# Pairwise products in quarter units between other work, all transposed groups moved by ScalarE

### Which function is being tuned?

```python
e = jnp.stack([tbl_f[ids[:, f]] for f in range(26)], axis=1)      # 2048 x 26 x 128
combined = jnp.concatenate([dense[:, None, :], e], axis=1)         # 2048 x 27 x 128
inter = jnp.einsum('bfd,bgd->bfg', combined, combined)             # 27 x 27 for each sample
z = jnp.concatenate([dense, inter[:, iu, ju]], axis=1)             # 351 pairs above the diagonal
h = jnp.concatenate([z, dense], axis=1)                            # 607 columns
h = jnp.maximum(h @ W_top1 + b_top1, 0.0)                          # 512
h = jnp.maximum(h @ W_top2 + b_top2, 0.0)                          # 256
y = h @ W_top3                                                     # 2048 x 1
```

### What does the change do?

A unit of products (64 matmuls) is cut into four quarters of 16. The quarters of unit 0 alternate with quarters of the second half of layer 2, those of unit 1 with the second tile's transposes, those of unit 2 with halves of the next block's first two selections (in the last block with layer-1 work); unit 3 stays in one piece. In block 0 the first tile's transposes stand among the selections from the fourth on. ScalarE moves all five groups of each tile; VectorE moves none. Splitting the weights stands after the second block's first selections on ScalarE, and after the first block's folds on VectorE. Layer 3 writes PSUM bank 2 instead of 5, and h1 lies ahead of dense_T in memory, so that the loaded weights no longer overlap dense_T.

The waits of the moves, on ScalarE and VectorE, and the order of their work:

```diff
-TR_BANKS = [[7, 4, 7, 4, 7], [6, 7, 6, 7, 6]]
+TR_BANKS = [[7, 4, 7, 4, 7], [7, 6, 7, 6, 7]]
-M3_BANK = 5
+M3_BANK = 2
...
         def moved(t, g):
-            mine, s = (GROUPS_ACT, s_tr_act) if g in GROUPS_ACT else (GROUPS_DVE, s_tr_dve)
-            return s, t * len(mine) + mine.index(g) + 1
+            return t * NG + g + 1
...
# ScalarE
-                    groups_out(0, 0, 2, 4)
+                        if 3 <= j < 3 + NG:
+                            groups_out(0, j - 3)
+                    groups_out(1, 0, 1, 2, 3, 4)
+                    dense_T_out(0)
+                    for j in range(4):
+                        select_out(1, j)
                     split_weights()
                 else:
-                    for j in range(4):
-                        select_out(n, j)
+                    if n >= 2:
+                        for j in range(4):
+                            select_out(n, j)
                     pairs_T_out(n - 1)
...
-                    for m in range(M1):
-                        select_out(n, 4 + m)
-                        h1_out(n - 1, m, M1_BANKS[m])
+                    select_out(n, 4)
+                    h1_out(n - 1, 0, M1_BANKS[0])
+                    select_out(n, 5)
+                    h1_out(n - 1, 1, M1_BANKS[1])
+                    select_out(n, 6)
                     groups_out(2 * n, 0)
+                    h1_out(n - 1, 2, M1_BANKS[2])
+                    select_out(n, 7)
+                    groups_out(2 * n, 1)
+                    h1_out(n - 1, 3, M1_BANKS[3])
+                    groups_out(2 * n, 2)
                     select_out(n, 8)
+                    groups_out(2 * n, 3, 4)
                     for m in range(M2):
                         h2_out(n - 1, m)
-                    groups_out(2 * n, 2)
+                    groups_out(2 * n + 1, 0, 1, 2, 3, 4)
                     y_out(n - 1)
-                    groups_out(2 * n, 4)
-                groups_out(2 * n + 1, 0, 2, 4)
-                dense_T_out(n)
+                    dense_T_out(n)
...
# VectorE
                     for i in range(COLS):
                         fold(n - 1, i)
+                    if n == 1:
+                        split_weights()
                     masks(n, 4, AHEAD)
...
-                groups_out(2 * n, 1, 3)
-                if n == 0:
-                    split_weights()
-                    masks(n, NS)
...
-                groups_out(2 * n + 1, 1)
                 masks(n, NS + 2)
-                groups_out(2 * n + 1, 3)
                 dense_T_rest(n)
```

TensorE:

```diff
+            def gram(n, u, q):
+
+                for j in range(q * UNIT // 4, (q + 1) * UNIT // 4):
...
                 if n == 0:
                     for j in range(NS):
-                        select(n, j)
-                    pe.wait_ge(s_ident, 16)
-                    transposes(0, 0, NG)
+                        select(0, j)
+                        if j == 3:
+                            pe.wait_ge(s_ident, 16)
+                        if 3 <= j < 3 + NG:
+                            transposes(0, j - 3)
                 else:
...
+                    select(n, 6)
+                    transposes(t, 0)
+                    layer1(n - 1, 2)
+                    select(n, 7)
+                    transposes(t, 1)
+                    layer1(n - 1, 3)
+                    transposes(t, 2)
                     select(n, 8)
+                    transposes(t, 3)
+                    transposes(t, 4)
                     layer2(n - 1, 0)
-                    transposes(2 * n, 1, 2)
-                    layer2(n - 1, 1)
-                    transposes(2 * n, 2, 4)
-                    layer3(n - 1)
-                    transposes(2 * n, 4, 5)
-                ahead(n, 0)
-                transposes(2 * n + 1, 0, 1)
-                pe.wait_ge(s_sel_out, NS * (n + 1))
-                wait_in_X(2 * n)
-                gram(n, 0)
-                transposes(2 * n + 1, 1, 3)
-                if n >= 1:
-                    pe.wait_ge(s_y, n)
-                gram(n, 1)
-                transposes(2 * n + 1, 3, 5)
-                ahead(n, 1)
-                wait_in_X(2 * n + 1)
-                gram(n, 2)
-                if n == BLOCKS - 1:
-                    last_dense(n, 0, 2)
-                gram(n, 3)
+                pe.wait_ge(s_sel_out, NS * (n + 1))
+                wait_in_X(t)
+                for q in range(4):
+                    gram(n, 0, q)
+                    if n:
+                        layer2(n - 1, 1, q, q + 1)
+                transposes(t + 1, 0)
+                if n:
+
+                    pe.wait_ge(s_h2, M2 * (n - 1) + 1)
+                gram(n, 1, 0)
+                if n:
+
+                    pe.wait_ge(s_h2, M2 * n)
+                transposes(t + 1, 1)
+                gram(n, 1, 1)
+                transposes(t + 1, 2)
+                gram(n, 1, 2)
+                transposes(t + 1, 3)
+                gram(n, 1, 3)
+                transposes(t + 1, 4)
+                if n:
+                    layer3(n - 1)
+                if more:
+                    select(n + 1, 0, 0, 2)
+                wait_in_X(t + 1)
+                gram(n, 2, 0)
+                if more:
+                    select(n + 1, 0, 1, 2)
+                gram(n, 2, 1)
+                if more:
+                    select(n + 1, 1, 0, 2)
+                gram(n, 2, 2)
+                if more:
+                    select(n + 1, 1, 1, 2)
+                else:
+                    last_dense(n, 0, 1)
+                gram(n, 2, 3)
+                if not more:
+                    last_dense(n, 1, 2)
+                for q in range(4):
+                    gram(n, 3, q)
```

More of the change, by code:

```diff
@@ L32 @@
 assert sorted(GATHERED + [1 + f for f in KEPT]) == list(range(FEATS))
-GROUPS_ACT, GROUPS_DVE = [0, 2, 4], [1, 3]
 SLOTS = 3
@@ L124, in dlrm_kernel @@
         pairs_T_lo = sb("pairs_T_lo", [P, NK, BLOCK], f32r)
+        h1_hi = sb("h1_hi", [P, M1, BLOCK], f32r)
+        h1_lo = sb("h1_lo", [P, M1, BLOCK], f32r)
         dense_T_hi = sb("dense_T_hi", [P, BLOCK], f32r)
         dense_T_lo = sb("dense_T_lo", [P, BLOCK], f32r)
-        h1_hi = sb("h1_hi", [P, M1, BLOCK], f32r)
-        h1_lo = sb("h1_lo", [P, M1, BLOCK], f32r)
         h2 = sb("h2", [P, M2, BLOCK])
@@ L156, in dlrm_kernel @@
         w2_raw = at("w2_raw", [P, M1, HID2], fp32, early + 8 * HID1 + 4 * NK * HID1)
-        assert early + 8 * HID1 + 4 * NK * HID1 + 4 * M1 * HID2 <= late
+        WEIGHTS_END = early + 8 * HID1 + 4 * NK * HID1 + 4 * M1 * HID2
+        assert WEIGHTS_END <= early + 8 * NK * BLOCK + 8 * M1 * BLOCK
         pick_raw = rows[0:1 + NS, SLOTS - 1].rearrange("p f d -> p (f d)")[:, 0:NS * P].rearrange(
@@ L193, in dlrm_kernel @@
         s_tr_act = sem("s_tr_act")
-        s_tr_dve = sem("s_tr_dve")
         s_gram = sem("s_gram")
@@ L348, in groups_out @@
             def groups_out(t, *groups):
+                if t == 0:
+                    act.wait_ge(s_pad, 1)
                 for g in groups:
@@ L353, in dense_T_out @@
             def dense_T_out(n):
-                act.wait_ge(s_tr_act, (2 * n + 2) * len(GROUPS_ACT))
+                act.wait_ge(s_tr_act, moved(2 * n + 1, 0))
                 if n >= 1:
@@ L479, in masks @@
                         mask(n * NS + j, c)
[L481 to L486, removed]
             def dense_T_rest(n):
@@ L529, in _ @@
                     masks(n, 5)
-                    for m in range(M1):
-                        masks(n, 6 + m)
-                        h1_rest(n - 1, m, M1_BANKS[m])
-                groups_out(2 * n, 1, 3)
-                if n == 0:
-                    split_weights()
-                    masks(n, NS)
+                    masks(n, 6)
+                    h1_rest(n - 1, 0, M1_BANKS[0])
+                    masks(n, 7)
+                    h1_rest(n - 1, 1, M1_BANKS[1])
+                    masks(n, 8)
+                    h1_rest(n - 1, 2, M1_BANKS[2])
+                masks(n, NS)
+                if n:
+                    h1_rest(n - 1, 3, M1_BANKS[3])
                 masks(n, NS + 1)
-                groups_out(2 * n + 1, 1)
                 masks(n, NS + 2)
-                groups_out(2 * n + 1, 3)
                 dense_T_rest(n)
@@ L560, in ids_to_psum, with select @@
                 last.then_inc(s_idp, 1)
-            def select(n, j):
+            def select(n, j, part=0, parts=1):
                 i, f = n * NS + j, KEPT[j]
[L564 to L572, removed]
-                    hot = onehot[0:ROWS_P, chunk_number(i, c) % RING, :]
[L574 to L595, removed]
+                if part == 0:
+                    pe.wait_ge(s_hot, i + 1)
+                    if i % 2 and (i + 1) // 2 + 1 < NS * BLOCKS // 2:
+                        ids_to_psum((i + 1) // 2 + 1)
+                    if n == 0:
+                        pe.wait_ge(s_lo, j + 1)
+                    if i >= 3:
+                        pe.wait_ge(s_sel_out, i - 2 if j == 2 else i - 1)
```

(64 more changed lines are left out.)

### What did one profiled run look like?

One profiled execution on the slowest core, in us unless ns is written; L12 is line 12 of the kernel. 1 busy time (PEld: TensorE's weight loads), 2 busy tenths in 40 slices (PEclk: granted clock), 3 DMA queues, 4 the chain that ended last, 5 costly groups with the idle time before them and its releaser, 6 DMA issues.

```text
span 423.6 us, 14445 instructions
## 1 busy us (share of the span) xinstructions
PE 358.7 (85%) x6328; PEld 326.3 (77%) x6328; DVE 310.8 (73%) x931; ACT 147.7 (35%) x232; POOL 261.3 (62%) x276
## 2 busy tenths in 40 slices
PE   1756638799979998899979998799979998899758
PEld 0755537699868987798869987699868987799556
DVE  3999586787589956995785956778589956894351
ACT  3551513133424243334413343133424253233502
POOL 6777777777777777777777477772677667100000
PEclk9998959699999999999977999699999999899998
DMA  8995212121222122221222122220222112000000
GB/s 170 270 265 154 58 51 65 53 58 50 72 53 58 51 62 63 53 55 52 69 58 52 43 52 61 57 52 25 60 58 53 50 46 59 17 0 2 3 4 2
DMA packets 16338, 26.85 MB, mean 63 GB/s; under 512 B 7413, under 2 KB 10181, under 8 KB 16276
## 3 DMA queue, kind: packets, MB, share of 16 engines
q0 software_dynamic: 8704, 17.84, 16.2%
q1 hardware_dynamic: 7572, 8.09, 7.7%
HBM read 25.91 MB, written 0.01 MB: 61 GB/s over the span
## 4 chain that ended last, share of the span: by engine, by line
PE 72%; DVE 15%; issue 9%; ACT 2%; DMA 1%; SPq 1%
PE ps L576 17%; PE ps L577 15%; PE ps L606 12%; PE ps L621 12%; DVE onehot L470 9%; PE ps L593 8%; PE ps L558 3%; DVE pairs L504 2%; PE ps L654 2%; DVE table_lo L436 2%; DVE pairs_T_lo L436 1%; PE ps L668 1%; DMA raw<-in_tbl 1%; PE ps L615 1%; SPq L250 1%
## 5 line engine op out<-in xcount | busy, mean ns | idle before, releaser
L306 POOL DMA_INDIRECT rows<-in_tbl,idx x272 | 261.1, 960 | 100.2 <-issue 79.3
L470 DVE TENSOR_SCALAR onehot<-ps 125x256 fp32r<-125x256 f32 x608 | 206.7, 414 | 0.1
L576 PE MATMUL ps<-onehot,table_hi 125*128 125x256 f32 x608 | 166.1, 307 | 10.2 <-DVE onehot L470 8.6
L577 PE MATMUL ps<-onehot,table_lo 125*128 125x256 f32 x608 | 159.2, 296 | 0.0
L576 PEld LDWEIGHTS ps<-onehot,table_hi 125*128 125x128 f32 x608 | 124.9, 205 | 16.7 <-DVE onehot L470 11.4
L577 PEld LDWEIGHTS ps<-onehot,table_lo 125*128 125x128 f32 x608 | 125.3, 206 | 1.0 <-issue 1.0
L346 ACT COPY X<-ps 128x256 f32<-128x256 f32 x72 | 47.9, 688 | 151.3 <-PE ps L577 108.9
L433 DVE COPY X<-ps 128x512 f32<-128x512 f32 x32 | 38.1, 1192 | 63.2 <-PE ps L593 63.2
L606 PE MATMUL ps<-X 128*32 128x26 f32 x4096 | 54.2, 195 | 25.6 <-issue 22.6
L606 PEld LDWEIGHTS ps<-X 128*32 128x32 f32 x4096 | 45.2, 109 | 36.0 <-issue 31.6
L314 ACT COPY X<-ps 128x384 f32<-128x384 f32 (+1 forms) x48 | 49.1, 1028 | 55.8 <-PE ps L593 54.6
(11 more groups left out here) (56 smaller groups left out, 288.2 us busy)
## 6 DMA issues: line engine op xcount, KB each, us to landing
rows<-in_tbl,idx POOLq DMA_INDIRECT x272
raw<-in_tbl SPq DMA_DIRECT2D x7, 448.0 KB
raw<-in_tbl SPq DMA_DIRECT2D x2, 560.0 KB
rows<-in_dense SPq DMA_DIRECT2D x16, 64.0 KB
w1d<-in_w SPq DMA_DIRECT2D x2, 256.0 KB
w_raw<-in_w SPq DMA_DIRECT2D x1, 512.0 KB, 13.1
w1p<-in_w SPq DMA_DIRECT2D x2, 246.0 KB
raw<-in_tbl SPq DMA_DIRECT2D x7, 52.0 KB
```

The source lines that it names most:

```text
L306: nc.gpsimd.indirect_dma_start(out=rows[:, t % SLOTS, GATHERED.index(col), :], out_offset=None, in_=tables[col - 1], in_offset=bass.Indire ...
L470: made = nc.vector.tensor_scalar(onehot[0:ROWS_P, q % RING, :], ps[0:ROWS_P, ID_BANKS[i // 2 % 2], half], float(c), None, ALU.is_equal)
L576: nc.tensor.matmul(dst, table_hi[0:ROWS_P, AT[f] + c, :], hot, start=c == 0, stop=False)
L577: done = nc.tensor.matmul(dst, table_lo[0:ROWS_P, AT[f] + c, :], hot, start=False, stop=last_c)
```

### What were the times without the change?

| what | value |
|---|---|
| time, median of 3 runs | 425.04 us (423.54 to 426.76) |
| profiled execution | 425.44 us, its span 423.6 us |
| TensorE busy | 358.7 us (85%) |
| VectorE busy | 310.8 us (73%) |
| ScalarE busy | 147.7 us (35%) |
| GpSimd busy | 261.3 us (62%) |
| mean granted TensorE clock | 0.948 |
| chain that ended last | PE 72%, DVE 15%, issue 9%, ACT 2% |

### What did the forecast say?

TensorE was taken to bound the kernel, so only its gaps, clock and start could pay: -7 (start) - 9 (gaps) - 4 (clock) + 9 (seams) + 2 (moves) = -9 us, so 416 us, range 402 to 430 us.

### What happened to the run time?

The edit saved 4.6% of the run time.

| what | before | after |
|---|---|---|
| time, median of 4 runs | 425.78 us | 405.58 us |
| ratio after / before | | 0.9538 (0.9479 to 0.9598) |
| profiled span | 423.6 us | 404.8 us |
| mean granted TensorE clock | 0.948 | 0.979 |
| TensorE at the lower clock, 2 x (1 - clock) x span | 44 us | 17 us |

The kernel became 20.2 us (4.6%) faster; 416 us were forecast. Ratios compare undisturbed runs alone, so that a ratio and the quotient of two medians can differ.

A forecast was written before the change was run, and what follows sets the result against it.

The forecast's parts named there:

- the gaps before the products: TensorE's 22.6 us idle before the products, read as instructions coming too slowly; longer work between quarters returns 9 us.
- the clock: TensorE's granted clock, 0.88 in the stretch from 217 us; steadier work may return 4 us over the whole run.
- The start: From 40 to 60 us: transposes hidden among selections, no VectorE wait for weights; 7 of 10.6 idle us saved.
- ScalarE's moves: ScalarE alone moves the second tile's five groups, 1.03 us each; 0.3 us per block on the path, 2 us lost.
- The seams: About ten more switches between kinds of matmul in each of eight blocks, 0.1 to 0.15 us each: 9 us lost.

### Why was the prediction wrong?

The direction, and each sign of the sum, came out as forecast; the size did not: -20.2 us where -9 us was predicted. The time lies inside the range (402 to 430 us), but more than twice the forecast gain came. The step that failed is the one about the gaps before the products, with the clock that hangs on them: 9 of the 22.6 us of these gaps were to go, and 19.1 us went.

**Main cause.** TensorE's waits called issue, time in which it waited for nothing that the profile shows, fell from 32.8 to 4.3 us, 28.5 us less in a change of 18.8 us of the span. 19 of the 21 waits before, 23.4 us, end 1.2 to 1.6 us after a 16 KB transfer of instructions: by these times TensorE ran out of instructions where short matmuls stood close together. Another, 8.8 us at the start, was the products standing behind a selection whose masks weren't made; a wait of 6.5 us for masks behind the moved weight split took its place. With the units of products (128 matmuls each in the trace) put back in one piece alone, issue rose from 4.3 to 13.6 us and the kernel took 414.79 us.

**The gaps before the products, -9 us forecast: the term that failed.** It took them rightly for instructions that come too slowly, and assumed that a good third would come back (9 of 22.6 us). They fell to 3.5 us, so the term was -19.1 us. With the units in one piece they are 12.5 us: the quarters account for about 9 us of the term. The other 10 us came with the rest of the change; ScalarE's moves are not it, as the gaps stay at 2.1 and 2.4 us when VectorE makes two of the five moves, and the new order of the units, which was not run alone, is what is left. A unit of 128 matmuls and 128 weight loads runs in 1.8 us, and transfers of some 256 instructions follow each other at 3.3 to 4.1 us; longer work between the short matmuls covered nearly the whole difference rather than a part.

**The clock, -4 us forecast.** The forecast sized it by one stretch. The time at the lower level fell from 44 to 17 us. In the blocks behind the second, three stretches of together 20 us went to none; the three blocks that held them had taken 50.2, 50.1 and 47.2 us against some 45.5 us of the others, 11 us more, of which about 4 us were longer waits. So some 7 us came from there, an estimate. That waits bring such drops, though not each wait one, is borne out by the changed kernel with two of the five moves back on VectorE, behind a mask that waits for TensorE: 2.0 us more of waiting in seven blocks, 51 us at the lower clock, 426.91 us.

**The start, -7 us forecast.** The size was right, by luck: the first layer-1 matmul came 8.3 us earlier (88.8 to 80.5 us). The reasons were half wrong. The transposes among the selections bring 4.9 us of it in the trace (with them behind the selections again, 409.45 us). But splitting the weights later, which the forecast counted as a gain because VectorE no longer waits for the weights ahead of the second block's masks, is a loss: with the split put back early the changed kernel took 396.09 us, 9.5 us less, and its first layer-1 matmul came at 72.6 us. So 16.2 us of gain and 7.9 us of loss made up the 8.3 us. What freed the start was TensorE's order, the products ahead of the selection that needs those masks: that alone, in the kernel before, brought the first product from 64.2 to 51.6 us and layer 1 from 88.8 to 84.4 us.

**The seams, +9 us forecast.** A seam is a change from one kind of matmul to another. The size came out as forecast. The chain of work that ended last in the changed kernel, start and us (L633 are the layers, L617 the products):

```profile
237.75 0.55 PE ps L633 x3
238.30 0.38 PE ps L617 x32
238.69 0.55 PE ps L633 x3
239.24 0.38 PE ps L617 x32
```

Three matmuls of layer 2 between two quarters take 0.55 us, where three in mid-run take 3 x 0.12 = 0.36 us: a seam costs 0.2 us there. In a block wholly at the full clock, the matmuls of layers 1 and 2 take 9.9 instead of 8.9 us of TensorE's time and the selections 19.4 instead of 19.0 us, some 9 us over the run. TensorE's time outside its waits stayed nearly the same (364 and 366 us), as the clock gave back most of what the seams took.

**ScalarE's moves, +2 us forecast.** The products wait 0.5 us for them in each of eight blocks, 3.7 us. A move took 1.14 us on average, not 1.03 us, which was a mean over fewer of the wide groups. With VectorE making two of the five moves in a hole of its own the waits went, and the kernel took 400.73 us, though the intervals overlap; so these moves are not a source of the gain, and at most a small cost.

What stays open: how the gain divides between quarters and order is known only roughly, 7 to 9 us for the quarters, since the stretches at the lower clock shift from kernel to kernel. Layer 3's other bank and the new place of h1 were not run alone.

### What carries over to other kernels?

A wait of TensorE that the profile puts to nothing, in mid-run of very short matmuls, should be held against the transfers on the instruction queue; if it ends a fixed time behind one, put longer matmuls between the short ones, for a seam of 0.2 us was cheaper than a gap of 1 to 2 us. Place a helper's work (a weight split, a move) where the engine that needs its next result has other work queued, and not behind an instruction that waits for that same engine. A wait of 2 us on TensorE can cost more than itself, since a stretch at the lower clock may follow.

### What did the hardware show?

- Instructions are a resource: 16 KB to 253 TensorE instructions, landing 3.3 to 4.1 us apart where the transfers follow each other most closely, with TensorE going on 1.2 to 1.6 us after a landing. Small matmuls, each with its weight load, used 256 in 1.8 us.
- The clock fell in stages that were mostly busy: TensorE was busy 11.79 of the 14.2 us ahead of one drop, with no single wait over 1.4 us in it, and the next 10.3 us ran at 0.50. The Trainium skill (TensorE: Matmul & The Clock Gate, Part 1) says that TensorE's clock is gated by how busy it has lately been, between 1.2 and 2.4 GHz; the two levels 0.50 and 1.00 are what these windows show.
- The same moves in two places of VectorE's order gave 426.91 and 400.73 us: 13.7 us of direct waits and 30 us more at the lower clock (51 against 21 us) made the difference.
